# Head and drain of a tiled mixing and quantised FFN kernel: a new order of loads, fill products, checks and last-tile stores

### What does this kernel compute?

```python
def reference(x, itok, W, w_gate, s_gate, w_up, s_up, w_down, s_down, inv_gate, inv_up, inv_inter):
    y = einsum('bct,bcd->bdt', x, W[itok]).reshape(-1, 512).astype(bfloat16)   # x (64, 32, 512), W (16, 32, 32)
    q, s = dynamic_quant(y, inv_gate)    # xs = y * inv; s = max(max|xs| / 127, 1e-8); q = clip(round(xs / s))
    u, r = dynamic_quant(y, inv_up)
    h = silu((q @ w_gate.T) * s * s_gate) * ((u @ w_up.T) * r * s_up)          # 512 -> 256
    h = clip(h, -10, 10).astype(bfloat16)
    p, v = dynamic_quant(h, inv_inter)
    return x + ((p @ w_down.T) * v * s_down).reshape(x.shape)                  # 256 -> 512
```

### What was edited?

In the head, SP's queue is in another order: the keys come in two loads with the state's keys in front of them, `inv_in` comes as two loads on two queues, and the up weights and x tile 3 are issued behind the write of `picked` instead of ahead of it. The 12 fill products ahead of tile 2's mixing are gone, the first group is 28, and two groups of three stand between `select` and `mix_in_batch`. The first tile's transposes are two separate steps around tile 2's mixing. The weight checks leave DVE and become ACT activations with an accumulated output, in the drain. The groups of the adding DMA are (0,4), (4,8), (8,10), (10,12). In the drain DVE's and PE's order is written out, 36 fill products are added, ACT takes `qm_out` of the last two tiles, the down products of tiles 14 and 15 get PSUM banks of their own, and tile 15's products, scaling, residual and store are done in two halves, on POOL and SP and on DVE and ACT.

The core of the diff:

```diff
-    WARM_UP = 24
+    WARM_UP = 28
...
-    GROUP = 4
-    GROUPS = 3
+    GROUPS = ((0, 4), (4, 8), (8, 10), (10, 12))
+    GROUPED = GROUPS[-1][1]
+    RING = 8
+    HALF = T // 2
...
+        def o_bank(t):
+            if t < TILES - 2:
+                return o_ps[:, :]
+            return qt_ps[1 - t % 2][:, :, :, :].rearrange("p a c r -> p (a c r)").bitcast(F32)
+
+        def last_bank(h):
+            return o_bank(TILES - 1)[:, 0:HALF] if h == 0 else gu_ps[0][:, 0, :]
...
             load_weight(0, w_gate)
+            sp.wait_ge(picked_in, 16)
+            sp.dma_start(picked_dram, picked[:, :]).then_inc(picked_out, 16)
             load_weight(1, w_up)
             load(3)
-            sp.wait_ge(picked_in, 16)
-            sp.dma_start(picked_dram, picked[:, :]).then_inc(picked_out, 16)
...
+            sp.wait_ge(res_done, TILES - GROUPED)
+            sp.dma_start(out_rows[(TILES - 1) * P:, 0:HALF], res[RES - 1][:, 0:HALF]).then_inc(last_stored, 16)
...
+            nc.gpsimd.memset(mix_all[:, EARLY:TILES, :], 0.0).then_inc(mix_zero, 1)
             pool.wait_ge(token_in, 16)
             pool.indirect_dma_start(picked[:, :], None, mix_w,
...
-            nc.gpsimd.memset(mix_all[:, EARLY:TILES, :], 0.0).then_inc(mix_zero, 1)
...
+            pool.wait_ge(last_ffn_done, 1)
+            last = TILES - 1
+            nc.gpsimd.tensor_tensor(res[RES - 1][:, 0:HALF], ffn[last % 2][:, 0:HALF],
+                                    x_sb[:, last * T:last * T + HALF], ALU.add).then_inc(res_done, 1)
...
+            def rest_in(m):
+                act.wait_ge(w_in[m], 16)
+                if m > 0:
+                    act.wait_ge(rest_done, m)
+                nc.scalar.activation(q[0][:, :, :].rearrange("p a b -> p (a b)"), low_bits(raw[0][:, m, :]), ACT.Copy,
+                                     accum_out=rest_most[:, m:m + 1]).then_inc(rest_done, 1)
...
+            quantise_mid(TILES - 2)
+            last_qm_out(TILES - 2)
+            rest_in(0)
+            quantise_mid(TILES - 1)
+            last_qm_out(TILES - 1)
+            rest_in(1)
+            rest_in(2)
+            act.wait_ge(last_res_done, 1)
+            act.dma_start(out_rows[(TILES - 1) * P:, HALF:T], res[RES - 1][:, HALF:T]).then_inc(last_stored, 16)
...
             choose(2, 0, CHOICES)
+            choose(3, 0, CHOICES)
             place(1)
-            choose(3, 0, CHOICES)
...
-            rest_in(0)
             amax_in(1)
             scales(1)
-            rest_in(1)
...
-                if i == 5:
-                    rest_in(2)
...
+            for h in range(2):
+                cols = slice(h * HALF, (h + 1) * HALF)
+                dve.wait_ge(last_down_done, h + 1)
+                nc.vector.scalar_tensor_tensor(ffn[last % 2][:, cols], last_bank(h),
+                                               scale[:, last + LAG, 2:3], s_out[:, cols],
+                                               ALU.mult, ALU.mult).then_inc(last_ffn_done, 1)
+            dve.wait_ge(last_ffn_done, 2)
+            nc.vector.tensor_tensor(res[RES - 1][:, HALF:T], ffn[last % 2][:, HALF:T],
+                                    x_sb[:, last * T + HALF:(last + 1) * T], ALU.add).then_inc(last_res_done, 1)
...
             select(2)
             select(3)
-            keep_warm(FILL)
+            first_transpose(0)
+            mix_in_batch(2)
+            first_transpose(1)
...
+            keep_warm(FILL)
+            transpose_mid(TILES - 2)
+            down(TILES - 3)
+            keep_warm(FILL // 2)
+            down(TILES - 2)
+            keep_warm(FILL)
+            transpose_mid(TILES - 1)
+            keep_warm(FILL // 2)
+            pe.wait_ge(qmt_out, TILES)
```

More of the change, by code:

```diff
@@ L23, in adaln_ffn @@
     TILES = B * C // P
+    HEADER = 2 * (CHOICES + PER)
     PARTS = 3
@@ L257, in _ @@
                     smooth_mid(i - 6)
-                if i - 9 >= 0 and (i - 9) % GROUP == GROUP - 1 and i - 9 < GROUP * GROUPS:
-                    add_group((i - 9) // GROUP)
-                if GROUP * GROUPS <= i - 9 < TILES - 1:
+                for g, (_, end) in enumerate(GROUPS):
+                    if i - 9 == end - 1:
+                        add_group(g)
+                if GROUPED <= i - 9 < TILES - 1:
                     residual(i - 9)
@@ L332, in _ @@
             act.dma_start(tokens[:, :], token.unsqueeze(1)).then_inc(token_in, 16)
-            act.dma_start(inv_in[:, :, :].rearrange("p a b -> p (a b)"),
-                          vectors[:, 0:2 * T].to_broadcast([P, 2 * T])).then_inc(inv_in_in, 16)
+            act.dma_start(inv_in[:, 1, :], vectors[:, T:2 * T].to_broadcast([P, T])).then_inc(inv_up_in, 16)
             act.preload_act_table(ACT.Silu)
-            for i in range(TILES + 6):
+            y_out(0)
+            y_out(1)
+            quantise(0)
+            first_q_out(0)
+            y_out(2)
+            first_q_out(1)
+            for i in range(3, TILES + 3):
                 if exists(i - 2):
@@ L510, in _ @@
             place(3)
-            rest_in(0)
             amax_in(1)
             scales(1)
-            rest_in(1)
-            for i in range(2, TILES + 6):
+            for i in range(2, TILES + 1):
                 if exists(i - 6):
@@ L545, in _ @@
                                                 ALU.subtract).then_inc(left_done, 1)
-                for p in range(RES):
+                for p in range(RES - 1):
                     dve.wait_ge(stored[p], 16)
-                dve.wait_ge(again_x, 16 * GROUP * GROUPS)
+                dve.wait_ge(last_stored, 32)
+                dve.wait_ge(again_x, 16 * GROUPED)
                 with dve.Fori(0, TILES) as turn:
@@ L692, in _ @@
                     down(i - 6)
-                if i == TILES + 3:
-                    add_rests()
+            keep_warm(FILL)
[7 more added lines that the diff above has]
+            pe.wait_ge(qmt_out, TILES)
+            for h in range(2):
+                for c in range(IC):
+                    product = nc.tensor.matmul(last_bank(h), qm_t[(TILES - 1) % 2][:, c, :],
+                                               bf16_top(raw[0][:, 2, c * T + h * HALF:c * T + (h + 1) * HALF]),
+                                               start=(c == 0), stop=(c == IC - 1))
+                product.then_inc(last_down_done, 1)
+            add_rests()
             pe.wait_ge(flag_done, 1)
```

174 lines of the change are left out of this document (97 added, 77 removed).

### What did one profiled run look like?

The page is one execution under the profiler, slowest core; times in us unless marked ns, Lnnn a source line. Parts: engine busy times, 40 slices in busy tenths (PEclk is TensorE's granted clock), DMA queues, the critical chain, the costliest instruction groups (busy, mean ns, idle before and its releaser), DMA issues.

```text
span 94.4 us, 1451 instructions
## 1 busy us (share of the span) xinstructions
PE 64.8 (69%) x417; PEld 39.3 (42%) x422; DVE 69.4 (74%) x154; ACT 58.4 (62%) x98; POOL 60.0 (64%) x62
## 2 busy tenths in 40 slices
PE   5879799985759679777797797887946652354000
PEld 5766579462435445344364254344424431010000
DVE  0540757949658899999999999999999968755000
ACT  0502053098789999499999989999998864100000
POOL 2055435065868988849899999899993425955000
PEclk9999999999999999999999999999999999755555
DMA  1669948788940330312218995903983702982991
GB/s 41 179 214 410 312 152 172 167 200 213 352 137 16 111 87 28 111 16 99 61 57 212 184 160 216 343 0 63 219 170 148 297 0 56 219 174 82 374 387 56
DMA packets 8041, 15.32 MB, mean 162 GB/s; under 512 B 2272, under 2 KB 2656, under 8 KB 7648
## 3 DMA queue, kind: packets, MB, share of 16 engines
q1 hardware_dynamic: 7152, 11.21, 37.5%
q0 software_dynamic: 512, 3.41, 18.1%
q10 hardware_dynamic: 368, 0.59, 1.7%
HBM read 7.61 MB, written 4.46 MB: 128 GB/s over the span
## 4 chain that ended last, share of the span: by engine, by line
DMA 22%; ACT 18%; issue 17%; POOL 13%; PE 10%; DVE 9%; SPq 3%; ACTq 1%; POOLq 0%
DMA picked<-in_mix_w,tokens 8%; DMA x_sb<-in_x 6%; ACT q_t L293 6%; ACT q L280 5%; POOL xs L216 5%; DMA tokens<-in_token 5%; POOL xm L230 4%; DMA picked_dram<-picked 3%; PE y_ps L584 3%; PE o_ps L645 3%; ACT qm L305 3%; POOL clipped L221 3%; ACT y_bf L273 2%; PE gu_ps L608 2%; SPq L189 2%
## 5 line engine op out<-in xcount | busy, mean ns | idle before, releaser
L216 POOL TENSOR_TENSOR xs<-y_bf,inv_in 128x1024 f32<-128x1024 bf16 x15 | 32.8, 2184 | 10.1 <-ACT y_bf L273 10.1
L608 PE MATMUL gu_ps<-raw,q_t 128*128 128x256 bf16 x128 | 17.3, 276 | 10.5 <-ACT q_t L293 10.1
L280 ACT ACTIVATE q<-xs,rscale 128x512 f32<-128x512 f32 x32 | 21.5, 716 | 4.4 <-DVE rscale L412 2.3
L584 PE MATMUL y_ps<-x_sb,mix_all 128*128 128x512 f32 x32 | 19.5, 696 | 1.8 <-DVE mix_all L370 0.9
L608 PEld LDWEIGHTS gu_ps<-raw,q_t 128*128 128x128 bf16 x128 | 10.9, 96 | 19.2 <-ACT q_t L293 16.7
L395 DVE TENSOR_REDUCE y_ps<-xs 128x2 f32<-128x1024 f32 x15 | 18.3, 1218 | 0.0
L273 ACT ACTIVATE y_bf<-y_ps 128x512 bf16<-128x512 f32 x16 | 9.4, 585 | 12.7 <-PE y_ps L584 12.7
L293 ACT ACTIVATE q_t<-qt_ps 128x1024 bf16<-128x1024 f16 x15 | 15.2, 1013 | 0.6 <-PE qt_ps L589 0.6
L589 PEld LDWEIGHTS qt_ps<-ident_f,q 128*128 128x128 f16 x128 | 8.1, 101 | 12.7 <-ACT q L280 10.8
L418 DVE TENSOR_TENSOR gu<-gu_ps,s_in 128x512 f32<-128x512 f32 x16 | 10.9, 684 | 2.3 <-PE gu_ps L608 2.3
L589 PE MATMUL qt_ps<-ident_f,q 128*128 128x128 f16 x128 | 10.3, 226 | 2.1 <-ACT q L280 2.1
(11 more groups left out here) (41 smaller groups left out, 63.5 us busy)
## 6 DMA issues: line engine op xcount, KB each, us to landing
x_sb<-in_x SPq DMA_DIRECT2D x16, 256.0 KB, 4.5
x_sb<-sums POOLq DMA_DIRECT2D x3, 1024.0 KB, 7.6
out<-x_sb SPq DMA_DIRECT2D x3, 1024.0 KB, 4.4
out<-res SPq DMA_DIRECT2D x4, 256.0 KB, 4.9
inv_in<-in_vectors ACTq DMA_DIRECT2D x1, 512.0 KB, 7.8
raw<-in_w_gate SPq DMA_DIRECT2D x1, 512.0 KB, 9.6
raw<-in_w_up SPq DMA_DIRECT2D x1, 512.0 KB, 10.7
raw<-in_w_down SPq DMA_DIRECT2D x1, 512.0 KB, 3.8
```

The costliest lines, as they stand in the source:

```text
L216: nc.gpsimd.tensor_tensor(xs[t % 2][:, :, :], y_bf[t % 2][:, :].unsqueeze(1).to_broadcast([P, 2, T]), inv_in[:, :, :], ALU.mult).then_inc( ...
L280: nc.scalar.activation(q[t % 2][:, m, :], xs[t % 2][:, m, :], ACT.Copy, bias=ROUND_TO_F16, scale=rscale[:, t, m:m + 1]).then_inc(q_done, 1)
L584: nc.tensor.matmul(y_ps[t % 2][:, :], mix_all[:, t, :], x_sb[:, t * T:(t + 1) * T], start=True, stop=True).then_inc(y_done, 1)
L608: last = nc.tensor.matmul(gu_ps[p][:, m, :], q_t[p][:, m, c, :], bf16_top(raw[j][:, m, c * I:(c + 1) * I]), start=(j == 0 and c == 0), sto ...
```

### What were the times without the change?

| | |
|---|---|
| median of 3 runs | 95.34 us (94.69 to 96.09) |
| the profiled execution: its own time, its span | 96.17 us, 94.4 us |
| mean granted TensorE clock | 0.932 |
| PE, PEld | 64.8 us (69%), 39.3 us (42%) |
| DVE | 69.4 us (74%) |
| ACT | 58.4 us (62%) |
| POOL | 60.0 us (64%) |
| DMA | 15.32 MB, 162 GB/s over the span |

### Did it help?

New time over old: 0.9598, so faster.

| | before | after |
|---|---|---|
| median of the runs of this comparison | 95.54 us (4 runs, 94.69 to 96.09) | 91.67 us (4 runs, 91.55 to 94.37) |
| ratio after to before, 95% interval | | 0.9598 (0.9506 to 0.9691) |
| profiled execution, its span | 96.17, 94.4 us | 91.55, 89.7 us |

Faster by 3.9 us; the forecast was 89.0, a gain of 6.3 on the median of 95.34. Some executions of a kernel come out over 1.5% above its fastest, mostly at a lower mean granted clock (here 94.37 us at 0.913, the profiled one at 0.972), and the ratios leave these out.

What follows compares the result with a forecast made beforehand. Bound by a DMA chain with PE close behind in the head, near-full DVE, ACT and POOL in the middle, DMA in the drain; -1.3 - 1.4 - 4.1 = -6.8 gives 89.4 or 88.5, said 89.0, range 86.7 to 92.2.

Steps and rivals of the forecast that it cites:

- Middle: Between tiles' smoothings: the down weights' check leaves DVE and the chain, step 4.89 to 3.58, -1.3 us.
- The delay of ACT: Middle: if ACT or POOL had their own delay behind the check, only half the gain, -0.7 us.
- Head: Start to tile 4's mixing: earlier gather, reordered PE work, mixing 4 at 23.8 in place of 25.25, -1.4 us.
- Now the 768 KB pass ahead of it in the same queue: Head: up weights and x tile 3 lengthen x tile 4's load of 5.85 us by up to another 2.1.
- Drain: Last addition to end: smaller last addition, 512 KB already stored, stores set the end at 90.3, -4.1 us.
- 1.1 + 2.65 + 1.2 = 5.0: Drain: two-tile last addition as first byte, data and store issue, 5.0 us in place of 7.6, landing at 83.2.
- New waits costed at nothing: Head: DVE's work behind the second keys, and up weights and x tile 3 behind the gather, cost 0 us.
- 91.7 and 0.4: Upper end of the 8-in-10 range: the unshortened addition's 91.7 plus 0.4 for half the middle's gain, 92.2 us.
- the half addition takes as long as the whole: Drain rival: last addition lands at 85.88 again, drain only -1.4, time 91.7 us; chance 0.14.
- The head gives nothing: Head rival: gather still takes 7.5 us or PE's clock rises a tile later, +0.7, time 91.1; chance 0.20.
- The clock rises in the first few us: Head rival: more early fills raise PE's clock early, head -2.2, time 88.2 us; chance 0.12.
- slower: Rival: PE stays at 1.2 GHz through the first tiles, 2.7 us a tile, 99.3 us with four; chance 0.04.

Runs made afterwards that it cites:

- the first profile: The changed kernel's first profiled execution against the kernel before: 91.55 us, span 89.7; median of its runs 91.67 us.
- the second: The changed kernel, unaltered, run again against the kernel before: median 90.88 us, ratio 0.9534, span 88.6.
- the new order of stores: Changed kernel with x tile 4's load ahead of down weights, stores of tiles 12 and 13 ahead of the last group's: 87.59 us, again 88.85.

### Why was the prediction right, and where its size was off?

The time lies in the range, near its upper end, and the sign, the mechanism of the middle and, but for one neighbour, that of the drain held. The size did not: the gain in the medians is 3.9 where 6.3 was forecast, the sum, 6.8, was 4.7 in the first profile and 5.8 in the second, and two of the rivals name a time nearer to 91.67 than the forecast does.

- *Middle*, forecast 1.3: 1.12, and 1.1 by the checks moved back. The step became 3.77 and not 3.58. The delay of ACT that the prediction allowed for is there, but it is 0.2 us and not half of the gain.
- *Head*, forecast 1.4: 0.37 in the first profile, 1.52 in the second. PE's part came near what was worked out: mixing 2 forecast at 16.3, was at 15.94, tile 0's products ended at 20.14 (20.1; they took 1.96 us in place of 1.10, since the clock came up during them), mixing 3 came 1.14 earlier (1.1). The term that was off is x tile 4's load, "it lands between 23.1 and 25.2, and I take 23.5": it landed at 24.83 and at 23.68. Its reason failed as well. "Now the 768 KB pass ahead of it in the same queue" is not what the trace shows: up weights and x tile 3 had landed at 16.8 and 17.5, before the load was issued. The down weights and s_out stood ahead of it, and with these behind it the load took 4.0 us. The gather ended at 11.95 and 11.42, forecast 11.2, but not for the 768 KB alone: with them back it ended at 12.62, so they are 1.2 of the 1.9 us by which 11.42 lies under 13.33, where the prediction gave them 2.1. That the 2.08 by which the gather is shorter in the first profile equals the 2.1 is luck: it is 1.33 in the second. That the tokens' landing moves by 1.28 us from run to run was in no term.
- *Drain*, forecast 4.05 before rounding: 3.2. The step that failed is "1.1 + 2.65 + 1.2 = 5.0". It took 6.4, because the store of tiles 8 and 9 that the split sets free flows beside it. Alone it took 4.8: the price by fixed parts and bytes was right to 0.2, the neighbour was left out. The prediction counted these 512 KB as gone already; they go while the addition runs. The tail behind the last byte was shorter: the share of 0.18 over 1.7 us puts that byte at 88.3, 1.4 before the end, not 2.1. With 0.1 more for the bytes, 1.4 + 0.1 - 0.7 = 0.8 is what is missing. The rate and the 0.85 before the first byte came as forecast.
- *The computation beside the stores.* ACT's check of 1.05 + 0.19 us stood in front of `qm`, as forecast, and `qm` followed it at once (80.31 + 0.19, 80.40). POOL's half residual took 0.96, not 0.65. SP's last half went out at 86.05, and the stream covered it. That the halves are hidden was shown by the kernel without them, with the new order of stores.
- *New waits costed at nothing.* DVE's wait for the second keys lasted 1.84 us, until 8.06, and PE lost nothing by it (0.15 idle at 10.43). At the upper clock level this fails: 2.18 us at 9.66. The up weights landed at 16.8 and not by 16, which PE, wanting them at 19, did not feel at the lower level.
- *The range.* "91.7 and 0.4" is 92.1, and half of the middle's gain is 0.65; the bound of 92.2 was 0.1 to 0.2 off by that, which decided nothing.

Of the rivals, "the half addition takes as long as the whole" has the nearest time, 91.7, and is wrong: 4.8 alone. "The head gives nothing" is next, 91.1. Its cause is not what happened, since the gather ended earlier and the clock rose at about the same time, near 19.8; but the first profile's head gave little all the same, by the tokens and x tile 4. So the time alone would have picked the wrong account; the stretches decide. "The clock rises in the first few us" is real in some executions, but its price was wrong: in the changed kernel's order it only makes PE wait, and the three profiles that show it there have spans of 89.8 to 92.2. In the profile without drain fills, which has the head's order unchanged:

```profile
5.91 1.10 PE L648 MATMUL y_ps<-x_sb,mix_all 128*128 128x512 f32 x2 [0.31 <-DVE mix_all L425]
...
15.87 0.63 PE L671 MATMUL gu_ps<-raw,q_t 128*128 128x256 bf16 x4 [1.59 <-DMA raw<-in_w_up]
...
23.20 2.08 PE L648 MATMUL y_ps<-x_sb,mix_all 128*128 128x512 f32 x2 [2.88 <-DMA x_sb<-in_x]
25.07 1.06 PE L653 MATMUL qt_ps<-ident_f,q 128*128 128x128 f16 x8
```

PE waited 1.59 us for the up weights and 2.88 for x tile 4, and came out of that at its lower level: mixing 2.08, transposes 1.06. The kernel with the checks on DVE shows the same in an execution of 91.64 us: waits of 1.61 and 2.29, then a mixing of 2.08. That is the mechanism of the "slower" rival, here behind a wait.

### What carries over to other kernels?

A gain at an early link of a chain is not a gain at its end: 1.2 us at the gather were 0.3 at PE, while moving the one load that PE waited for landed it 3.3 us earlier. Follow the chain to whoever waits last, and check by the landings which bytes really stand in front of it. An addition priced from rows in which it ran alone must be priced again with the transfers that the change sets free beside it. And in a queue that is served in order, put what is ready first: two stores moved ahead of a waiting one were worth 1.1 us, as much as the whole move of the checks. Before a lower time is credited to an edit, compare the stretches of the trace that the edit can reach: the same kernel had spans of 85.4 and 87.2 us, as its clock rose early or late.
